# Weights halved in larger parts in the first batches, and small work of three engines put at the same maxima

## The chip, the cores and the metric

The kernel runs on one core of a Trainium2 chip. Its time is device microseconds (us) of one execution; the runs of the kernel before gave a median of 715.28 us (three runs, 712.98 to 716.14). One further execution was recorded by the profiler, and all rows below are of that one. PE is the matrix engine, DVE the vector engine, ACT the scalar engine, POOL the GpSimd engine, and SP issues most of the DMAs. A row that begins with PEld is a weight load of PE.

## The reference

A gated cross-attention block followed by a mixture-of-experts layer, on 16 batches of 128 x 512:

```python
x = x + tanh(g_xattn) * xattn(layernorm(x), ctx, ctx, gamma)   # 8 heads of 16 rows, 512 x 512 scores each
x = x + tanh(g_ffn) * ffn(layernorm(x), ...)                   # down, top 2 of 8 experts, shared expert, up, core
```

In the attention, for each batch and head: `softmax(q^T k / 4) v`, summed over 512 keys. All inputs are float32, and the kernel splits each operand of a product into a high and a low float16 part, so that weights come from DRAM as float32 and are halved into `whi` (the float16 value) and `wlo` (the rest) on the chip before the second layer uses them.

## The kernel before

The program has two stages. The attention runs over 16 batches in windows: window w is the call `body(ck, w)` of each engine, w from -1 to 17, with windows 4 to 13 in a hardware loop of five turns with two windows each. The expert layer follows and is not touched by the change.

In window w, **PE** computes for batch w the scores in natural layout (`nat`, 16 pairs of products, k = 0 to 15, two PSUM buffers), from which **DVE** takes the 16 row maxima (`mx`, line 716). For the batch whose maxima are known PE computes the transposed scores into three PSUM banks (`ring`, line 557), **ACT** takes their exponentials into `P` (line 641), and PE multiplies these with the values into `pv` (line 570). Per maximum k there are two `ring` tiles, one `nat` pair and half a step of `pv`. PE's order is `pe_jobs`; a step is two maxima. The matrix of maxima is turned (`m`, line 580, twice a window, once for each group of four heads), read by ACT (`mrow`, line 651), and written by a small DMA of ACT's queue into the row of `QS` that the `ring` products of that group then use. `vt` (line 589) turns the context into values: two `ring` tiles, which ACT copies into `VT` (line 660). After the last `pv` of a group ACT copies the sums out (`U`, line 619).

DVE does its small work between maxima, after the k that `PLACED` names: `stats` and `aggr` (mean and variance for the next batch, lines 691 and 694), `recip` (`rc`, line 705), `xstats` and `xaggr` (the same of the finished rows, lines 697 and 701).

**POOL** takes its jobs from `pool_jobs` in order: the numerator of batch w-2 (`na`, `nb`, `num`), keys and queries of batch w+1 (`kh`, `kl`, then seven for the queries, `ql` last), the norm of batch w-3 (`xnegm` to `x1t`), one part of the weights (`whi` line 806, `wlo` line 810; 1,600 columns each window), and `att`, `x1` of batch w-2. Weights come in from `in_wall` into two buffers in turn (`XA`, `u`), one load of 800 KB a window.

**SP** issues DMAs in the order of its `body`, and a wait in it holds up all that follows. Within window w: `x` of w+2; `U` to DRAM (`den_scratch`); weights; the sums back in another layout (`dc`, which `recip` on DVE waits for); `xr`; context of w+2 (it waits for `vt`); `khl` to DRAM (`k_scratch`) and back as `KS`; `rc` out; `qhl` to DRAM and back as `QS`; `rd`; then, before the change, the finished rows (`u_rows`, `x_rows`) and the second group's `KS` and `QS`. The first `nat` of the next window waits for these stacks.

Semaphores count jobs in the planned order, so an engine that waits for a POOL job waits for all POOL jobs ahead of it too.

Of the kernel before, what the change touches and what calls it, by code (L numbers as in the profile page):

```python
# [24 lines left out]
ALU = mybir.AluOpType  # L25
# [4 lines left out]
B, D, L = 16, 128, 512  # L30
# [19 lines left out]
NCOL = C_UP + 2 * L  # L50
WCH = NCOL // B

# [179 lines left out]
def attention(nc, c, keep, sb, ps, sem, x, ctx_kv, gx, gf, gamma, wall, const, ones, x1s, us, sq, sk, sd):  # L232
# [6 lines left out]
    wst = [v[:, :, :].rearrange("p t q -> p (t q)")[:, 0:WCH] for v in (XA, u)]  # L239

# [51 lines left out]
    def pe_jobs(w):  # L292
        jobs = []
        for s in range(STEPS):
            t, n = divmod(STEPS * w + s - BEHIND, STEPS)
            before, m = divmod(STEPS * w + s - BEHIND - 1, STEPS)
            for half in range(2):
                if 0 <= t < B:
                    jobs += [("st", t, n, 2 * half), ("st", t, n, 2 * half + 1)]
                if w < B:  # L300
                    jobs.append(("nat", w, 2 * s + half))
                if 0 <= before < B and m % 4:
                    jobs.append(("pv", before, m, half))
# [27 lines left out]
    def dve_small(w):  # L331
# [3 lines left out]
               ([(w - 2, "recip")] if B <= w < B + 2 else [])  # L335

    def pool_jobs(w):
        jobs = []
        if 2 <= w < B + 2:
            jobs += [(w - 2, n) for n in ("na", "nb", "num")]  # L340
        if w + 1 < B:
            keys, queries = ("kh", "kl"), ("negm", "veps", "rstd", "rs", "qf", "qh", "ql")
            jobs += [(w + 1, n) for n in (("rstd",) if w < 0 else keys + queries)]
        if w >= 3:
            jobs += [(w - 3, n) for n in ("xnegm", "xveps", "xrstd", "u", "x1t")]
        if 0 <= w < B:
            jobs += [(w, "whi"), (w, "wlo")]
        if 2 <= w < B + 2:
            jobs += [(w - 2, "att"), (w - 2, "x1")]
        return jobs  # L350

    for w in range(-1, B + 3):
# [11 lines left out]
        if 0 <= w < B:  # L364
            t_wl[w % 2].plan(w)
            for g in range(2):
                t_m[g].plan(w)
# [28 lines left out]
    def sync(sp, tail):  # L396
# [29 lines left out]
        def load_weights(ck, n):  # L426
            ck.wait(t_pool, n - 2, "wlo")
            sp.dma_start(wst[n % 2], wall[:, bass.ds(ck.index(n) * WCH, WCH)]).then_inc(t_wl[n % 2].sem, 16)

        def body(ck, w):  # L430
# [13 lines left out]
            if t >= 0:  # L444
                ck.wait(t_ev, t, 1)
                for g in range(2):
                    r = DH * (1 - g)
                    sp.dma_start(sd[ck.index(t), 0].rearrange("(j g) q -> g j q", g=2)[g], U[g][r:P:32, :]).then_inc(t_ds.sem, 16)
            if 2 <= w < B - 1:
                load_weights(ck, w + 1)  # L450
            if t >= 0:
# [278 lines left out]
    def gpsimd(pool, tail):  # L730
        pool.memset(minus_half[:, :], -0.5).then_inc(t_vt.sem, 1)
        def job(ck, b, what):
# [71 lines left out]
            elif what == "whi":  # L804
                ck.wait(t_wl[i], b)
                done(pool.tensor_copy(whi[:, bass.ds(ck.index(b) * WCH, WCH)], wst[i]))
            elif what == "wlo":
                ck.wait(t_pool, b, "whi")
                cols = bass.ds(ck.index(b) * WCH, WCH)
                done(pool.tensor_tensor(wlo[:, cols], wst[i], whi[:, cols], ALU.subtract))  # L810

# [87 lines left out]
def ffn(nc, c, keep, sb, ps, sem, ends, x1s, us, bcol, b2, rw, rb, upb, coreb, const, out):  # L899
# [1268 lines left out]
    def gpsimd(pool):  # L2168
# [38 lines left out]
        def rest():  # L2207
# [30 lines left out]
        return {(1, "whi"): output_bias, (B - 3, "xnegm"): some(("uhp", 0), ("uhp", 1)),  # L2238
                (B - 2, "att"): some(("uhp", 2), ("uhp", 3))}, rest
# [25 lines left out]
```

## Time and profile before

| | |
|---|---|
| median of three runs | 715.28 us (712.98 to 716.14) |
| the profiled execution | 710.11 us, span 708.3 us |
| busy in the span | PE 93%, ACT 75%, DVE 72%, POOL 66% |
| attention, first to last maximum | 14.05 to 344.9 us |
| a window of the loop | 20.71 us |

The span begins with the first instruction. Busy shares are means over two stages: in the attention DVE, ACT, PE and POOL are all near full, and in the expert layer PE alone is. A timeline row gives start, duration, engine, line, operation, output and input tiles and the count of equal instructions merged into the row; in brackets stands how long the engine idled before it and what ended that.

### The profile page before, as it was taken

What the parts mean: (1) busy time and instruction counts of PE and PEld (TensorE: products, weight loads), DVE (VectorE), ACT (ScalarE), POOL (GpSimd) and SP (SyncE); (2) the same over time, 40 slices, a digit from 0 to 9 for tenths busy, and PEclk for the clock granted to TensorE, in tenths of its full rate; (3) what the DMA queues carried; (4) which work ended last, traced back from release to release, by engine and by line L of the source; (5) the groups of instructions that cost most, each with busy time, mean ns of one, the idle gap of its engine ahead of it and who ended that gap; (6) DMA issues with size and microseconds to landing.
All of it is one profiled execution on the core that took longest, in us unless ns stands there. A gap on an engine that the chain in (4) does not pass through costs nothing.

```text
span 708.3 us, 20683 instructions
## 1 busy us (share of the span) xinstructions
PE 658.9 (93%) x6005; PEld 352.0 (50%) x6005; DVE 513.1 (72%) x859; ACT 531.0 (75%) x1125; POOL 466.0 (66%) x464
## 2 busy tenths in 40 slices
PE   1799999999999999999999998879999999999998
PEld 0122223223333332322345554458999999998744
DVE  3989999999999999999779675574443444344466
ACT  2399999889999999999888567358677777777411
POOL 3557698888888988895947622504665675675722
PEclk9999999999999999999999999999999999999999
DMA  6646575666666556656235652549989779686587
GB/s 197 219 140 197 188 247 174 198 210 203 193 211 222 181 190 212 192 176 191 96 118 169 231 177 99 182 106 162 167 122 134 117 124 123 101 117 95 60 285 258
DMA packets 128177, 120.15 MB, mean 170 GB/s; under 512 B 64101, under 2 KB 97637, under 8 KB 128105
## 3 DMA queue, kind: packets, MB, share of 16 engines
q1 hardware_dynamic: 114680, 104.09, 50.4%
q0 software_dynamic: 12192, 14.16, 13.2%
q10 hardware_dynamic: 1232, 0.98, 0.4%
q8 instruction: 40, 0.66, 0.4%
q14 instruction: 33, 0.26, 0.1%
HBM read 60.25 MB, written 49.10 MB: 154 GB/s over the span
## 4 chain that ended last, share of the span: by engine, by line
PE 69%; DVE 11%; issue 6%; DMA 5%; POOL 3%; ACT 2%; SPq 1%; another core or an unknown queue 1%; DVEq 0%; POOLq 0%; ACTq 0%
PE EH L1331 23%; PE Y L1331 15%; PE pv L570 13%; PE ring L557 8%; DVE mx L716 7%; PE nat L545 5%; ACT P L641 2%; DVE statx L697 1%; POOL y_sums L2229 1%; DMA dc<-den_scratch 1%; PE ring L589 1%; DMA k_scratch<-khl 1%; DMA QS<-q_scratch 1%; PE ring L580 1%
## 5 line engine op out<-in xcount | busy, mean ns | idle before, releaser
L716 DVE TENSOR_REDUCE mx<-nat 128x2 f32<-128x1024 f32 x256 | 296.5, 1212 | 20.7 <-PE nat L545 19.7
L641 ACT ACTIVATE P<-ring 128x512 f32<-128x512 f32 x512 | 279.2, 602 | 18.0 <-PE ring L557 8.0
L2229 POOL DMA_INDIRECT y_sums<-ysb,to x74 | 124.1, 1677 | 90.7 <-DVE ysb L2163 73.3
L570 PE MATMUL pv<-P,VT 128*32 128x256 f32 x2048 | 157.6, 391 | 0.4
L545 PE MATMUL nat<-KS,QS 48*128 48x512 f16 x512 | 111.0, 395 | 24.8 <-DMA QS<-q_scratch 14.4
L557 PE MATMUL ring<-QS,KS 49*128 49x512 f16 x512 | 123.0, 390 | 8.1 <-ACT P L641 7.9
L1331 PE MATMUL EH<-XA,whi 128*128 128x256 f16 (+1 forms) x688 | 104.4, 258 | 0.0
L1331 PE MATMUL Y<-whi,u 128*128 x592 | 104.0, 273 | 0.1
L2113 DVE TENSOR_TENSOR u<-X,u 128x512 f16<-128x512 f32 x62 | 42.7, 689 | 65.0 <-ACT u L1737 65.0
L570 PEld LDWEIGHTS pv<-P,VT 128*32 128x32 f32 x2048 | 43.9, 108 | 90.5 <-issue 43.2
L557 PEld LDWEIGHTS ring<-QS,KS 49*128 49x128 f16 x512 | 32.2, 93 | 110.6 <-ACT P L641 93.9
L1331 PE MATMUL EH<-XA,wlo 128*128 128x256 f16 (+1 forms) x344 | 84.4, 258 | 0.0
L1331 PE MATMUL Y<-wlo,u 128*128 x296 | 80.7, 273 | 0.0
L1731 ACT ACTIVATE X<-EH,bcur 128x256 f32<-128x256 f32 x124 | 63.2, 560 | 16.4 <-PE EH L1331 10.0
L1331 PEld LDWEIGHTS EH<-XA,whi 128*128 x688 | 63.9, 98 | 5.8
L1331 PEld LDWEIGHTS Y<-whi,u 128*128 128x128 f16 x592 | 57.9, 98 | 7.0 <-issue 0.3
L545 PEld LDWEIGHTS nat<-KS,QS 48*128 48x128 f16 x512 | 25.9, 94 | 38.6 <-DVE mx L716 21.2
L1737 ACT CAST u<-X 128x512 f16<-128x512 f32 x62 | 38.3, 618 | 5.2
L1331 PEld LDWEIGHTS EH<-XA,wlo 128*128 x344 | 33.7, 98 | 2.9
L1331 PEld LDWEIGHTS Y<-wlo,u 128*128 128x128 f16 x296 | 28.9, 98 | 3.2
L1745 ACT CAST uh<-Y 128x256 f16<-128x256 f32 x16 | 6.0, 372 | 31.2 <-PE Y L1580 31.2
L1713 ACT ACTIVATE X<-EH,bcur 128x128 f32<-128x128 f32 x48 | 18.1, 456 | 13.5 <-PE EH L1331 6.9
(282 smaller groups left out, 1036.0 us busy)
## 6 DMA issues: line engine op xcount, KB each, us to landing
XA<-in_wall SPq DMA_DIRECT2D x8, 800.0 KB, 4.4
u<-in_wall SPq DMA_DIRECT2D x8, 800.0 KB, 4.3
QS<-q_scratch SPq DMA_DIRECT2D x64, 96.0 KB, 2.5
KS<-k_scratch SPq DMA_DIRECT2D x62, 96.0 KB, 2.2
X<-in_x SPq DMA_DIRECT2D x16, 256.0 KB, 2.9
q_scratch<-qhl SPq DMA_DIRECT2D x16, 256.0 KB, 2.1
xr<-in_x SPq DMA_DIRECT2D x16, 256.0 KB, 3.7
rd<-den_scratch SPq DMA_DIRECT2D x16, 256.0 KB
```

Source lines behind the costliest of these rows:

```text
L545: m = pe.matmul(nat[k % 2][:, a, :], QS[i][r, g, n, q0:q0 + P], KS[i][r, g, n, :], start=True, stop=True)
L557: pe.matmul(ring[place[key] % 3][:, :], KS[i][r, g, n, lb * P:lb * P + P], QS[i][r, g, n, :], start=True, stop=True).then_inc(t_ring.sem, 1)
L570: m = pe.matmul(pv[32 * j:32 * j + 32, q], VT[i][:, lb, g, j, :], Pb[4 * (s % 2) + j][:, q], start=(lb == 0 and half == 0), stop=(lb == 3) ...
L580: pe.transpose(ring[place[key] % 3][0:16, 0:P], mx[:, g, :, :].rearrange("p a k -> p (a k)"), ident).then_inc(t_ring.sem, 1)
L641: act.activation(Pb[4 * (s % 2) + j][:, :], bank[:, :], ACT.Exp).then_inc(t_use.sem, 1)
L716: dve.tensor_reduce(mx[:, k // 8, :, k % 8], nat[k % 2][:, :, :], AX.X, ALU.max).then_inc(t_max.sem, 1)
L1331: m = pe.matmul(dst, l, r, start=first and n == 0, stop=last and n == 2, skip_group_check=skip)
L1713: m = act.activation(af[j % 2][:, tile, 0:P], EH[j % 2][:, 0, tile * P:(tile + 1) * P], ACT.Gelu, bias=bcur[:, j % 2, tile:tile + 1], scal ...
L1731: m = act.activation(af[j % 2][:, tile, :], EH[j % 2][:, n, s * BLK:(s + 1) * BLK], ACT.Gelu, bias=bcur[:, j % 2, tile:tile + 1], scale=bc ...
L1737: act.copy(ah[j % 2][:, 2 * n:2 * n + 2, :], af[j % 2][:, 2 * n:2 * n + 2, :]).then_inc(t_ah.sem, 1)
L2113: dve.tensor_tensor(al[j % 2][:, 2 * n:2 * n + 2, :], af[j % 2][:, 2 * n:2 * n + 2, :], ah[j % 2][:, 2 * n:2 * n + 2, :], ALU.subtract).th ...
L2229: pool.indirect_dma_start(out=ysum[:, :], out_offset=bass.IndirectOffsetOnAxis(ap=to[:, j % 2, a:a + 1], axis=0), in_=ysb[j % 2][:, a, :], ...
```

## The change

The 25,600 columns of weights are no longer cut into 16 parts of 1,600 but into 18: parts 0 to 4 have 1,600, 1,920, 1,920, 1,600 and 1,920 columns, parts 5 to 17 have 1,280. POOL halves part 0 in window 0, parts 1, 2 and 3 in window 1 (part 1 between keys and queries), part 4 in window 2, and part w+2 in window w after that. The weights of a window stand ahead of the norm job (`xnegm` ...) instead of behind it. SP loads two parts in window 1 and two in window 2, and stores the finished rows behind the second group's stacks. On PE the first `m` of a window and the two `vt` move; on DVE `stats`, `aggr`, `xstats` and `xaggr` move.

```diff
-WCH = NCOL // B
+FEW = (1600, 1920, 1920, 1600, 1920)
+WCH = (NCOL - sum(FEW)) // (B - 3)
...
-            if s == 0 and 1 <= w <= B:
-                jobs.append(("m", w - 1, 1))
-            if s == 1 and w < B:
-                jobs += [("vt", w, 0), ("vt", w, 1)]
-            if s == 4 and w < B:
-                jobs.append(("m", w, 0))
+                if s == 1 and half == 0 and 1 <= w <= B:
+                    jobs.append(("m", w - 1, 1))
+                if s == 1 and w < B:
+                    jobs.append(("vt", w, half))
+                if s == 4 and half == 1 and w < B:
+                    jobs.append(("m", w, 0))
...
+    def chunks(w):
+        n = {0: [0], 1: [2, 3], 2: [4]}.get(w, [w + 2])
+        return [(k, part) for k in n for part in ("whi", "wlo")]
...
-            jobs += [(w + 1, n) for n in (("rstd",) if w < 0 else keys + queries)]
+            jobs += [(w + 1, n) for n in (("rstd",) if w < 0 else keys)]
+            if w == 1:
+                jobs += [(1, "whi"), (1, "wlo")]
+            jobs += [(w + 1, n) for n in queries if w >= 0]
+        if 0 <= w < B:
+            jobs += chunks(w)
         if w >= 3:
             jobs += [(w - 3, n) for n in ("xnegm", "xveps", "xrstd", "u", "x1t")]
-        if 0 <= w < B:
-            jobs += [(w, "whi"), (w, "wlo")]
...
+            if w == 2:
+                load_weights(ck, 4)
             if 2 <= w < B - 1:
-                load_weights(ck, w + 1)
+                load_weights(ck, w + 3)
...
             if w == 1:
                 load_weights(ck, 2)
+                load_weights(ck, 3)
...
+            if b < B:
+                stack(ck, b, 1, 1)
+                stack(ck, b, 1, 0)
             if s >= 0:
                 ck.wait(t_pool, s, "u")
...
-            if b < B:
-                stack(ck, b, 1, 1)
-                stack(ck, b, 1, 0)
...
-        PLACED = {1: ("stats",), 2: ("aggr",), 5: ("recip",), 6: ("xstats",), 7: ("xaggr",)}
+        PLACED = {0: ("stats",), 1: ("aggr",), 5: ("recip",), 8: ("xstats",), 9: ("xaggr",)}
```

How this moves instructions shows at three places. On DVE, window 3 (written out ahead of the loop) stood thus; `stats` and `mv` are `stats` and `aggr`, `statx` and `mvx` are `xstats` and `xaggr`:

```order
L691 BN_STATS stats<-X 128x6
L716 TENSOR_REDUCE mx<-nat 128x2
L694 BN_AGGR mv<-stats 128x2
L716 TENSOR_REDUCE mx<-nat 128x2 x3
L705 RECIPROCAL rc<-dc 128x32
L716 TENSOR_REDUCE mx<-nat 128x2
L697 BN_STATS statx<-ao 128x6
L716 TENSOR_REDUCE mx<-nat 128x2
L701 BN_AGGR mvx<-statx 128x2
L716 TENSOR_REDUCE mx<-nat 128x2 x8
```

and stands thus after the change:

```order
L711 BN_STATS stats<-X 128x6
L736 TENSOR_REDUCE mx<-nat 128x2
L714 BN_AGGR mv<-stats 128x2
L736 TENSOR_REDUCE mx<-nat 128x2 x4
L725 RECIPROCAL rc<-dc 128x32
L736 TENSOR_REDUCE mx<-nat 128x2 x3
L717 BN_STATS statx<-ao 128x6
L736 TENSOR_REDUCE mx<-nat 128x2
L721 BN_AGGR mvx<-statx 128x2
L736 TENSOR_REDUCE mx<-nat 128x2 x6
```

`stats` now follows maximum 0 instead of 1, and `xstats` follows maximum 8 instead of 6. On PE, in window 1 from maximum 1's `pv` on, the order was

```order
L570 MATMUL pv<-P,VT 32x256 x8
L580 MATMUL ring<-cst,mx 16x128
L557 MATMUL ring<-QS,KS 128x512 x2
L545 MATMUL nat<-KS,QS 128x512 x2
L570 MATMUL pv<-P,VT 32x256 x4
L557 MATMUL ring<-QS,KS 128x512 x2
L545 MATMUL nat<-KS,QS 128x512 x2
L570 MATMUL pv<-P,VT 32x256 x4
L589 MATMUL ring<-cst,X 128x128 x4
```

and is now

```order
L590 MATMUL pv<-P,VT 32x256 x8
L577 MATMUL ring<-QS,KS 128x512 x2
L565 MATMUL nat<-KS,QS 128x512 x2
L590 MATMUL pv<-P,VT 32x256 x4
L600 MATMUL ring<-cst,mx 16x128
L609 MATMUL ring<-cst,X 128x128 x2
L577 MATMUL ring<-QS,KS 128x512 x2
L565 MATMUL nat<-KS,QS 128x512 x2
L590 MATMUL pv<-P,VT 32x256 x4
L609 MATMUL ring<-cst,X 128x128 x2
```

The turning of the maxima (`ring<-cst,mx`) has moved one maximum back, and the two turnings of the context (`ring<-cst,X`) now have a maximum between them. On SP, in window 1, the context and the weights were followed by the keys:

```order
L424 DMA X<-in_ctx_kv 128x512
L428 DMA XA<-in_wall 128x1600
L476 DMA k_scratch<-khl 128x1024
L477 DMA k_scratch<-khl 128x512
L404 DMA KS<-k_scratch 48x2x512 x2
```

and are now

```order
L440 DMA X<-in_ctx_kv 128x512
L445 DMA XA<-in_wall 128x1920
L445 DMA u<-in_wall 128x1600
L496 DMA k_scratch<-khl 128x1024
L497 DMA k_scratch<-khl 128x512
L420 DMA KS<-k_scratch 48x2x512 x2
```

Ahead of the keys of batch 2 stand now 3,520 columns of weights instead of 1,600.

## Rows read from the trace of the kernel before

**Rows 1.** Window 9: busy us (instructions) of PE, PEld, DVE, ACT, POOL; clock; DMA.

```profile
206.41:227.12 20.71, 19.95 (x202) 6.47 (x205) 19.84 (x22) 19.33 (x42) 18.40 (x22) 1.00 0.62 202
```

**Rows 2.** Timeline of DVE in window 9, from maximum 4 on.

```profile
206.41 2.36 DVE L716 TENSOR_REDUCE mx<-nat 128x2 f32<-128x1024 f32 x2 [0.76 <-PE nat L545]
208.69 0.34 DVE L705 RECIPROCAL rc<-dc 128x32 f32<-128x32 f32 x1
...
210.02 0.68 DVE L697 BATCH_NORM_STATS2 statx<-ao 128x6 f32<-128x512 f32 x1
...
223.15 0.68 DVE L691 BATCH_NORM_STATS2 stats<-X 128x6 f32<-128x512 f32 x1
...
227.12 2.36 DVE L716 TENSOR_REDUCE mx<-nat 128x2 f32<-128x1024 f32 x2 [0.75 <-PE nat L545]
```

**Rows 3.** Timeline of ACT over the same stretch.

```profile
207.30 4.04 ACT L641 ACTIVATE P<-ring 128x512 f32<-128x512 f32 x7 [0.25 <-PE ring L557]
...
213.59 0.27 ACT L651 ACTIVATE mrow<-ring 16x128 f16<-16x128 f32 x1 [0.29 <-PE ring L580]
...
221.19 0.58 ACT L619 COPY U<-pv 128x512 f32<-128x512 f32 x1
...
223.28 0.27 ACT L651 ACTIVATE mrow<-ring 16x128 f16<-16x128 f32 x1
...
225.99 0.77 ACT L660 COPY VT<-ring 128x128 f32<-128x128 f32 x4
```

**Rows 4.** Timeline of POOL over the same stretch.

```profile
210.80 1.16 POOL L796 TENSOR_TENSOR qhl<-qf,qhl 128x512 f16<-128x512 f32 x1
212.07 0.23 POOL L756 TENSOR_SCALAR lnx<-mvx 128x1 f32<-128x1 f32 x1
...
215.63 1.52 POOL L806 CAST whi<-u 128x1600 f32 x1
217.37 3.23 POOL L810 TENSOR_TENSOR wlo<-u,whi 128x1600 f32 x1 [0.23 <-POOL whi L806]
```

**Rows 5.** DMA issues of SP over the same stretch.

```profile
216.38 0.38 SPq L491 DMA_DIRECT2D u_rows<-un  x1
...
217.71 0.89 SPq L404 DMA_DIRECT2D KS<-k_scratch  x2
...
221.99 1.33 SPq L448 DMA_DIRECT2D den_scratch<-U  x2
```

**Rows 6.** Timeline of DVE, maximum 4 of window 3 and of window 15.

```profile
80.45 2.36 DVE L716 TENSOR_REDUCE mx<-nat 128x2 f32<-128x1024 f32 x2 [0.76 <-PE nat L545]
...
330.37 2.36 DVE L716 TENSOR_REDUCE mx<-nat 128x2 f32<-128x1024 f32 x2 [0.82 <-PE nat L545]
```

**Rows 7.** DMA issues of SP in windows 1 and 2.

```profile
38.95 0.43 SPq L428 DMA_DIRECT2D XA<-in_wall  x1
...
47.02 0.81 SPq L404 DMA_DIRECT2D KS<-k_scratch  x2
...
58.53 0.34 SPq L454 DMA_DIRECT2D dc<-den_scratch  x1
```

**Rows 8.** Timeline of PE, the first `nat` of window 2.

```profile
54.33 0.39 PE L545 MATMUL nat<-KS,QS 48*128 48x512 f16 x2 [1.02 <-DMA QS<-q_scratch]
```

**Rows 9.** Busy times as in rows 1, in the stretch of window 1 with the fullest DMA.

```profile
40.00:42.00 2.00, 2.00 (x24) 0.45 (x23) 2.00 (x3) 1.73 (x5) 1.83 (x4) 1.00 1.06 378
```

**Rows 10.** DMA issues of the page, one line: count, KB each, median us to landing.

```profile
u<-in_wall SPq DMA_DIRECT2D x8, 800.0 KB, 4.3
```

**Rows 11.** Timeline of DVE: `recip` of window 2, and `xstats` after the last maximum.

```profile
62.39 0.34 DVE L705 RECIPROCAL rc<-dc 128x32 f32<-128x32 f32 x1
...
346.95 0.69 DVE L697 BATCH_NORM_STATS2 statx<-ao 128x6 f32<-128x512 f32 x1 [2.06 <-POOL ao L753]
```

**Rows 12.** DMA packets of ACT's queue between 227.20 and 227.50 us: packets, MB, share.

```profile
q10 hardware_dynamic: 18, 0.00, 6.4%
```

**Rows 13.** Timeline of PE, first `ring` products of the second group, windows 9 to 10.

```profile
228.69 0.39 PE L557 MATMUL ring<-QS,KS 49*128 49x512 f16 x2
```

More of the change, by code:

```diff
@@ L50 @@
 NCOL = C_UP + 2 * L
-WCH = NCOL // B
+FEW = (1600, 1920, 1920, 1600, 1920)
+WCH = (NCOL - sum(FEW)) // (B - 3)
+assert sum(FEW) + (B - 3) * WCH == NCOL
 PARTS = 3
@@ L238, in attention @@
     ct = [X[:, 2 + i, :] for i in range(2)]
-    wst = [v[:, :, :].rearrange("p t q -> p (t q)")[:, 0:WCH] for v in (XA, u)]
+    wst = [v[:, :, :].rearrange("p t q -> p (t q)") for v in (XA, u)]
     def stacks(i):
@@ L335, in dve_small, with chunk @@
                ([(w - 2, "recip")] if B <= w < B + 2 else [])
+    def chunks(w):
+        n = {0: [0], 1: [2, 3], 2: [4]}.get(w, [w + 2])
+        return [(k, part) for k in n for part in ("whi", "wlo")]
+    def chunk(ck, n):
+        if n < len(FEW):
+            return slice(sum(FEW[:n]), sum(FEW[:n + 1])), FEW[n]
+        return bass.ds(sum(FEW) + (ck.index(n) - len(FEW)) * WCH, WCH), WCH
     def pool_jobs(w):
@@ L364, in attention @@
         if 0 <= w < B:
-            t_wl[w % 2].plan(w)
+            for n in {0: (0, 1), 1: (2, 3), 2: (4,)}.get(w, (w + 2,)):
+                t_wl[n % 2].plan(n)
             for g in range(2):
@@ L427, in load_weights @@
             ck.wait(t_pool, n - 2, "wlo")
-            sp.dma_start(wst[n % 2], wall[:, bass.ds(ck.index(n) * WCH, WCH)]).then_inc(t_wl[n % 2].sem, 16)
+            cols, many = chunk(ck, n)
+            sp.dma_start(wst[n % 2][:, 0:many], wall[:, cols]).then_inc(t_wl[n % 2].sem, 16)
         def body(ck, w):
@@ L805, in job @@
                 ck.wait(t_wl[i], b)
-                done(pool.tensor_copy(whi[:, bass.ds(ck.index(b) * WCH, WCH)], wst[i]))
+                cols, many = chunk(ck, b)
+                done(pool.tensor_copy(whi[:, cols], wst[i][:, 0:many]))
             elif what == "wlo":
                 ck.wait(t_pool, b, "whi")
-                cols = bass.ds(ck.index(b) * WCH, WCH)
-                done(pool.tensor_tensor(wlo[:, cols], wst[i], whi[:, cols], ALU.subtract))
+                cols, many = chunk(ck, b)
+                done(pool.tensor_tensor(wlo[:, cols], wst[i][:, 0:many], whi[:, cols], ALU.subtract))
         def body(ck, w):
@@ L862, in free_hosts @@
     def free_hosts(eng):
-        eng.wait_ge(t_pool.sem, t_pool.at[B - 2, "wlo"])
+        eng.wait_ge(t_pool.sem, t_pool.at[B, "wlo"])
         eng.wait_ge(t_ring.sem, t_ring.at[B - 1, "vt", 1])
     def free_weights(eng):
-        eng.wait_ge(t_pool.sem, t_pool.at[B - 1, "wlo"])
+        eng.wait_ge(t_pool.sem, t_pool.at[B + 1, "wlo"])
     def free_last(eng):
@@ L2236, in rest @@
                 pool.tensor_tensor(*summands(n), ALU.add).then_inc(t_pool.sem, 1)
-        return {(1, "whi"): output_bias, (B - 3, "xnegm"): some(("uhp", 0), ("uhp", 1)),
+        return {(2, "whi"): output_bias, (B - 3, "xnegm"): some(("uhp", 0), ("uhp", 1)),
                 (B - 2, "att"): some(("uhp", 2), ("uhp", 3))}, rest
```

## The prediction

> **What bounds the kernel now.** I read the busy times by window first, then the timelines of the four engines over one turn of the loop, then the DMA issues of the first windows. The expert layer behind the attention is left alone by the change, so only the attention's end can move.
>
> A window of the loop takes 20.71 us: maximum 4 begins at 206.41 and again at 227.12 [rows 2]. In it PE is busy 19.95 us, DVE 19.84, ACT 19.33 and POOL 18.40 [rows 1], so no engine has much to spare and the waits tell more than the shares. DVE waits once, 0.75 us, for the scores of maximum 4 [rows 2]; what it must do is 20.71 - 0.75 = 19.96 us. ACT waits twice, 0.25 us for the `ring` tile behind the values' copies and 0.29 us for the turned maxima [rows 3]; its work, with the small gaps between instructions, is 20.71 - 0.54 = 20.17 us. POOL has next to no slack: `ql` ends at 211.96 and the norm's first job starts at 212.07, and the weights' second half waits 0.23 us for the first and nothing else [rows 4]. So POOL would hold the window near 20.7 us even if the others sped up.
>
> The waits come from extras at different places. ACT's lie at maxima 0 to 4: the copy of `U` at 221.19, `mrow` at 223.28, four copies to `VT` in 0.77 us at 225.99 [rows 3]. They hold PE up through the three `ring` banks, and DVE runs dry before maximum 4. DVE's own extras come next, `rc` 0.34 and `statx` 0.68 us between maxima 5 and 7 [rows 2]. With two `nat` buffers they hold PE up in turn, and then ACT waits 0.29 us for PE's `m` behind maximum 9. Each engine makes up its delay while another has its own.
>
> The first windows are bound otherwise. In window 1, SP issues the weights at 38.95, then the keys, and goes on at 47.02 when the keys have landed in DRAM [rows 7]; the stacks so come late, and PE waits 1.02 us at the first product of window 2 [rows 8].
>
> **The change part by part.** POOL, windows 3 to 15: the weights take 217.37 + 3.23 - 215.63 = 4.97 us for 1,600 columns [rows 4], so 1,280 take 0.8 of it, 3.98: 0.99 us less, at most 19.72 us a window. That frees the others; it shortens nothing by itself.
>
> DVE and PE, the same windows: `stats` behind maximum 0 lies beside ACT's copy of `U`, `xstats` behind 8 beside the other copy. `vt` in two pieces leaves a pair of `ring` tiles between them, so ACT always has one to read, and PE reaches `m` behind maximum 9 without DVE's delay. Both ACT waits go, and ACT's 20.17 us becomes the floor, above DVE's 19.96 and POOL's 19.72. I add 0.08 us for hand-overs that stay: 20.25 a window. The bounds are 20.17 and the present 20.71. From maximum 4 of window 3 at 80.45 to that of window 15 at 330.37 are twelve windows, 249.92 us [rows 6], so 249.92 - 12 x 20.71 = 1.4 us are lost beside the regular window. The new order puts `u_rows` and `x_rows` behind the second stacks, 217.71 - 216.38 = 1.33 us of SP's time ahead of the sums' DMA [rows 5]. At 221.99 that one goes out 0.22 us after `U` is done (221.19 + 0.58) [rows 3, 5], so where SP is late already, in windows 3 to 5, it gets later. I take 2.0 us there, between 1.4 and 1.4 + 1.33 = 2.7. Twelve windows: 12 x 20.25 + 2.0 = 245.0, which is **-4.9 us**.
>
> Window 1: ahead of the keys of batch 2 stand now 3,520 columns, 1,920 more (983 KB). SP also waits for part 1 to be halved before it issues part 3, but the DMA engines have part 2 to move meanwhile. At the fullest rate of that window, 378 GB/s [rows 9], the addition takes 983 / 378 = 2.6 us; it is at least 0 if idle queues take it, and at most 1.2 x 4.3 = 5.2 if it costs as much as a load by itself [rows 10]. The stacks already are what window 2 waits for [rows 8], so nothing hides it: **+2.6 us**. POOL's extra halving there lies in its waits for the statistics and for `U` and costs nothing; if that cover were too short, POOL's na would start late, beside the same shifted window.
>
> Window 2: SP loads 3,200 columns ahead of `dc` and the keys, 1,600 more (819 KB), 819 / 378 = 2.2 us [rows 9], at most 4.3 [rows 10], at least 0. `dc`, issued at 58.53, had landed when DVE took it at 62.39 without a wait [rows 7, 11]; by how much is not shown. `dc` 2.2 us later stops DVE for 0 to 2.2, of which 0.75 falls into its wait at the next maximum 4. Between 0 and 1.45 I take **+1.0 us**, nearer the upper end, since the stacks of window 3 wait behind the same loads.
>
> The row of maxima of the second group is written by ACT's queue, now one maximum and one copy later: two exponentials at 4.04 / 7 = 0.58 us and half of the 0.77 us for `VT` [rows 3], some 1.5 us. In the loop its DMA goes out near 223.6, behind `mrow` [rows 3]; its packets move between 227.20 and 227.50 [rows 12], when the weights issued just after it are nearly through, and PE needs it at 228.69 [rows 13]. The weights then are a fifth shorter, so it should come no later: 1.2 us of cover, cost 0, at most 0.3 a window if its way keeps the 3.9 us from 223.6 to 227.5.
>
> The Trainium skill, DMA: Bandwidth & Descriptors, section Queues, rings and completion order, says that a DMA engine takes turns between the queues that have work, packet by packet. Rows 12 disagree: ACT's small DMA waited 3.6 us while SP's queue moved weights. By the page the row would be early even in window 2, with its two loads; by the trace it is 2.2 us later there, 0.6 past its need, and the sum would be 0.6 higher where `dc` does not cover it already. The trace decides, and I leave it within window 2's bound.
>
> After the last maximum, `xstats` waited 2.06 us for POOL [rows 11], whose weights are shorter and now ahead of the norm. PE's products still set that end: **-0.3 us**, between 0 and -1.
>
> Sum: -4.9 + 2.6 + 1.0 - 0.3 = -1.6 us. The profiled execution took 710.11 us (span 708.3), so 708.5; the runs' median stands 5.2 above it, and 715.28 - 1.6 = **713.7 us**.
>
> **Rivals.** The early loads are hidden. The queues stand nearly still after the burst in window 1 for some microseconds, and `xr` and context loads could give way. Then -4.9 - 0.3 - 0.8 (windows 3 to 5 as before) = -6.0: 709.3. Against it speaks PE's wait for the stacks [rows 8].
>
> The early loads cost their full length (slower). In windows 1 and 2 one SP queue carries the weights ahead of the keys; each added load costs its landing time, 5.2 and 4.3 - 0.75 us [rows 10], while the loop gains 4.9 and the end 0.3: +3.55, 718.8. It decides from 5.2 us on for the two windows together. For it speaks that 800 KB, keys and context took from 38.95 to 47.02 [rows 7]; against it, that landing has a fixed part, which is paid once.
>
> The window stays. If PE's hand-overs and not ACT bind, maxima go at PE's pace, 19.95 us busy without its stalls [rows 1], and the window falls to 20.6 only: 12 x 0.11 = 1.3 gained less 0.6 of SP, +2.6 +1.0: +2.9, 718.2. PE's many short waits for ACT's exponentials speak against it.
>
> **How the numbers follow.** No change can be told within 0.5%, 3.6 us: 711.7 to 718.9. My forecast has 0.47, its own range 711 to 716; hidden loads 0.27; full loads 0.12; the window stays 0.14. Faster: the hidden case and a fifth of the forecast's, 0.36; slower: half of the full loads and a little of the window that stays, 0.09; same 0.55. The range of 708.5 to 718.5 leaves out about 2 in 10.
>
> **What would show it.** Right: maximum 4 comes every 20.2 to 20.3 us, ACT's waits of 0.25 and 0.29 us gone, POOL idling some 0.5 us a window before na or the norm; the first `nat` of window 2 at about 57 and maximum 4 of window 3 at about 84. Wrong: windows still at 20.6 or more, or window 2 starting at 54, or `rc` waiting for `dc` in every turn, which would say that SP's order, not ACT, is the new bound.

## The result and the profile after

| | before | after |
|---|---|---|
| median of 42 runs each | 715.2 us (710.29 to 720.63) | 717.5 us (711.71 to 722.22) |
| the profiled execution | 710.11 us, span 708.3 | 719.4 us, span 717.5 |
| first to last maximum ends | 344.90 us | 350.54 us |
| behind the last maximum | 363.4 us | 367.0 us |

The ratio is 1.0032, interval 1.0017 to 1.0048: the change costs 2.3 us where 1.6 were to be gained. The profiled executions lie 9.3 us apart (5.6 up to the last maximum, 3.7 behind it) and so show more than the medians; a second profile of each, below, shows which part belongs to the kernels.

Timeline of DVE after, maximum 4 of windows 2, 3, 4, 5 and 15 (start, duration, and in brackets the idle time before); windows 3 and 15 answer to [rows 6].

```profile
66.13 1.23 DVE L736 TENSOR_REDUCE mx<-nat 128x2 f32<-128x1024 f32 x1 [0.42 <-PE nat L565]
...
86.08 2.36 DVE L736 TENSOR_REDUCE mx<-nat 128x2 f32<-128x1024 f32 x2 [0.24 <-PE nat L565]
...
106.31 1.23 DVE L736 TENSOR_REDUCE mx<-nat 128x2 f32<-128x1024 f32 x1 [0.33 <-PE nat L565]
...
130.68 1.23 DVE L736 TENSOR_REDUCE mx<-nat 128x2 f32<-128x1024 f32 x1 [0.35 <-PE nat L565]
...
336.01 1.23 DVE L736 TENSOR_REDUCE mx<-nat 128x2 f32<-128x1024 f32 x1 [0.26 <-PE nat L565]
```

Two delays stand in these rows. Maximum 4 of window 3 is 5.6 us later than before (86.08 for 80.45). From window 3 to window 15 the same 249.9 us pass as before, though the last nine windows take 20.52 us each for 20.75: all that these and the other windows gain is lost between 106.31 and 130.68, 24.4 us for 21.0 before.

The first delay, in the DMA issues of SP in window 1, answering to [rows 7]:

```profile
39.80 0.43 SPq L445 DMA_DIRECT2D XA<-in_wall  x1
40.27 1.06 SPq L445 DMA_DIRECT2D u<-in_wall  x1
...
41.85 0.43 SPq L497 DMA_DIRECT2D k_scratch<-khl  x1
49.08 0.81 SPq L420 DMA_DIRECT2D KS<-k_scratch  x2
...
50.41 0.43 SPq L497 DMA_DIRECT2D q_scratch<-qhl  x1
54.93 0.81 SPq L420 DMA_DIRECT2D QS<-q_scratch  x2
```

From the issue of the last part of the keys' write to SP's next issue 7.2 us pass (before, from 40.83 to 47.02, 6.2), and 4.5 for the queries' write. Before, these were 2.35, from 48.34 to

```profile
50.69 1.80 SPq L404 DMA_DIRECT2D QS<-q_scratch  x2
```

PE after, as in [rows 8]:

```profile
57.66 0.61 PE L565 MATMUL nat<-KS,QS 48*128 48x512 f16 x2 [3.87 <-DMA QS<-q_scratch]
```

The two products take 0.61 us, before 0.39. Busy times as in [rows 1], the third column from the end being the granted clock:

```profile
58.00:64.00 6.00, 6.00 (x39) 1.62 (x37) 4.26 (x5) 2.70 (x7) 5.13 (x9) 0.50 0.83 274
```

TensorE was granted 0.50, its 1.2 GHz level, from 57.2 to 64.0 us: 39 matmuls in 6 us, 64 before. So the products start 3.3 us late, but maximum 4 of the window comes 6.0 late (66.13 for 60.12). Of both, 0.5 us stood there already at maximum 4 of window 1 (39.93 for 39.45).

The second delay, SP's issues at the end of its round for window 3:

```profile
99.01 0.43 SPq L516 DMA_DIRECT2D x_rows<-ao  x1
99.49 0.97 SPq L1230 DMA_DIRECT2D y_sums<-zs  x2
100.50 2.67 SPq L1233 DMA_DIRECT2D y_sums<-zs  x4
...
104.34 1.35 SPq L465 DMA_DIRECT2D den_scratch<-U  x2
...
107.11 0.34 SPq L473 DMA_DIRECT2D dc<-den_scratch  x1
```

Six zero fills (L1230, L1233) stand ahead of the sums' DMA (`den_scratch`). It goes out 2.0 us before maximum 4 of window 4. In the profile of before it went out 3.8 us before that maximum (at 101.03), behind the same six fills:

```profile
97.23 1.33 SPq L448 DMA_DIRECT2D den_scratch<-U  x2
```

After the change DVE waits for `dc`, and PE for DVE:

```profile
111.63 0.35 DVE L725 RECIPROCAL rc<-dc 128x32 f32<-128x32 f32 x1 [2.96 <-DMA dc<-den_scratch]
```
```profile
113.12 0.39 PE L565 MATMUL nat<-KS,QS 48*128 48x512 f16 x2 [2.58 <-DVE mx L736]
114.24 0.39 PE L565 MATMUL nat<-KS,QS 48*128 48x512 f16 x2 [0.52 <-DVE mx L736]
```

Here too the clock falls at once (24 matmuls in 3.2 us, for 38 to 40 in three other profiles that show the full clock there):

```profile
115.40:118.60 3.20, 3.20 (x24) 0.56 (x17) 2.96 (x4) 1.46 (x3) 1.01 (x3) 0.50 0.59 190
```

The regular windows, answering to [rows 1 to 3]: two windows' busy times, and ACT's one long wait in the first.

```profile
213.32:233.98 20.66, 19.83 (x202) 6.44 (x205) 20.00 (x21) 19.34 (x41) 18.47 (x23) 1.00 0.63 200
233.98:254.36 20.38, 19.73 (x202) 6.38 (x205) 19.89 (x22) 19.35 (x41) 16.74 (x21) 1.00 0.62 191
```
```profile
215.60 0.60 ACT L661 ACTIVATE P<-ring 128x512 f32<-128x512 f32 x1 [0.31 <-PE ring L577]
```

Both waits of [rows 3] are gone, but in some windows another of 0.3 us stands at a later exponential; a window without it takes 20.38. The view prints no wait of ACT in that window, and yet ACT idles 20.38 - 19.35 = 1.03 us in it, in pieces too short to be printed.

### The profile page after: what moved, and what is told of

It reads as the page before. It is cut to its first block, busy times and chain, and to the rows that moved or that the text cites. A ratio compares the mean times of both kernels' runs of the same rounds, so it can differ in the third digit from the quotient of the medians.

```text
span 717.5 us, 20699 instructions
## 1 busy us (share of the span) xinstructions
PE 662.2 (92%) x6005; PEld 352.2 (49%) x6005; DVE 514.3 (72%) x859; ACT 531.9 (74%) x1125; POOL 465.6 (65%) x468
## 4 chain that ended last, share of the span: by engine, by line
PE 64%; DMA 14%; POOL 7%; DVE 4%; ACT 4%; issue 4%; SPq 3%; ACTq 0%; DVEq 0%; POOLq 0%
PE EH L1352 21%; PE Y L1352 14%; PE pv L590 12%; PE ring L577 8%; PE nat L565 4%; DMA k_scratch<-khl 3%; DMA QS<-mrow 3%; ACT P L661 2%; DMA q_scratch<-qhl 2%; DMA y_sums<-ysb,to 2%; DMA QS<-q_scratch 2%; POOL wlo L831 1%; POOL y_sums L2250 1%; SPq L420 1%; DVE mx L736 1%
## 5 line engine op out<-in xcount | busy, mean ns | idle before, releaser
L736 DVE TENSOR_REDUCE mx<-nat 128x2 f32<-128x1024 f32 x256 | 297.8, 1213 | 22.9 <-PE nat L565 22.2
L590 PE MATMUL pv<-P,VT 128*32 128x256 f32 x2048 | 159.7, 396 | 0.4
L565 PE MATMUL nat<-KS,QS 48*128 48x512 f16 x512 | 114.6, 400 | 27.1 <-DMA QS<-q_scratch 18.0
L769 POOL TENSOR_TENSOR ao<-tn,rd 128x512 f32<-128x512 f32 x16 | 20.8, 1303 | 28.4 <-DMA rd<-den_scratch 28.4
L2184 DVE TENSOR_TENSOR ysb<-Y,gcur 128x512 f32<-128x512 f32 x29 | 20.0, 688 | 13.8 <-PE Y L1352 9.5
```

Of the source, the lines that this page charges most:

```text
L565: m = pe.matmul(nat[k % 2][:, a, :], QS[i][r, g, n, q0:q0 + P], KS[i][r, g, n, :], start=True, stop=True)
L590: m = pe.matmul(pv[32 * j:32 * j + 32, q], VT[i][:, lb, g, j, :], Pb[4 * (s % 2) + j][:, q], start=(lb == 0 and half == 0), stop=(lb == 3) ...
L736: dve.tensor_reduce(mx[:, k // 8, :, k % 8], nat[k % 2][:, :, :], AX.X, ALU.max).then_inc(t_max.sem, 1)
L769: done(pool.tensor_tensor(ao[i][:, :], tn[:, :], rd[:, :], ALU.mult))
L2184: dve.tensor_tensor(ysb[j % 2][:, :, :], EY[j % 2], gcur[:, j % 4, :].unsqueeze(2).broadcast_to([P, 2, LAT]), ALU.mult).then_inc(t_dve.sem, 1)
```

## The experiments

Every run, in us. "Into 2" is the time from maximum 4 of window 1 to that of window 2, "4" from window 4's to window 5's, "3 to 15" the twelve windows of the sum, "regular" the mean of the last nine of these; each is a difference of two starts of DVE's rows. (The texts written ahead name some of these stretches by the window in which they end.)

| run | ratio to before | into 2 | 4 | 3 to 15 | regular | last maximum ends | behind it |
|---|---|---|---|---|---|---|---|
| before, shown | | 20.67 | 20.97 | 249.92 | 20.75 | 344.90 | 363.4 |
| e8 before again | (one run) | 20.32 | 23.52 | 251.67 | 20.76 | 347.37 | 365.3 |
| after, shown | 1.0032 (1.0017 to 1.0048) | 26.20 | 24.37 | 249.93 | 20.52 | 350.54 | 367.0 |
| e0 after again | 1.0033 (1.0009 to 1.0057) | 20.76 | 22.91 | 248.96 | 20.58 | 345.93 | 367.6 |
| e1 | 1.0118 (1.0087 to 1.0149) | 19.95 | 24.76 | 257.90 | 21.31 | 352.94 | 366.6 |
| e2 | 1.0077 (1.0050 to 1.0105) | 24.51 | 27.06 | 254.56 | 20.69 | 354.17 | 365.6 |
| e3 | 1.0105 (1.0071 to 1.0138) | 24.57 | 23.81 | 254.41 | 21.09 | 354.04 | 366.1 |
| e4 | 1.0108 (1.0071 to 1.0146) | 27.58 | 25.64 | 250.68 | 20.47 | 356.02 | 366.6 |
| e5 | 0.9988 (0.9968 to 1.0009) | 20.49 | 21.44 | 250.80 | 20.86 | 345.88 | 363.9 |
| e6 | 0.9999 (0.9973 to 1.0024) | 20.59 | 27.29 | 256.14 | 20.80 | 350.73 | 365.1 |
| e7 | 1.0005 (0.9977 to 1.0033) | 26.31 | 20.43 | 245.12 | 20.44 | 345.15 | 366.4 |
| e9 | 0.9923 (0.9894 to 0.9951) | 20.18 | 20.67 | 247.11 | 20.54 | 342.53 | 368.4 |
| e10 | 0.9908 (0.9876 to 0.9939) | 20.85 | 20.47 | 246.29 | 20.46 | 341.25 | 365.9 |
| e11 | 0.9899 (0.9871 to 0.9927) | 20.30 | 20.49 | 246.12 | 20.45 | 341.69 | 364.8 |
| e12 | 0.9966 (0.9948 to 0.9984) | 20.32 | 20.71 | 248.56 | 20.71 | 344.15 | 369.2 |
| e13 | 0.9976 (0.9957 to 0.9995) | 20.59 | 24.88 | 250.75 | 20.58 | 346.35 | 367.2 |

Four theories stood at the start: the early loads (with the clock's fall that they cause), SP's new order of the stores, SP's fills, and the placement itself.

**Both kernels again: e0 and e8.** No edit.

> The changed kernel once more, unaltered. If the late start of window 2 (maximum 4 at 66.1 us, 6.1 later than before, half of it at a granted clock of 0.5) and the long window 4 (24.4 us, rc waiting 3.0 for dc) belong to the program, both come again within 1 us and the ratio is again about 1.003. If they belong to the one profiled execution, at least one of them is gone and the profiled time is nearer to 715.

> The kernel before once more, for a second profiled execution. The profile shown took 710.1 us, 5 below the median of its runs, with one stretch of 3.4 us at half the granted clock. If executions differ by such stretches and by what PE waits for ahead of them, this one shows more of them (in window 2, window 4 or the experts' part) and takes 713 to 717 us, with 365 us or more behind the last maximum for 363.4. If the 5 us are spread evenly over the run, the stretches are the same and every window is longer by some 0.1 us.

Of e0's two alternatives each came half: the ratio is 1.0033, window 4 is long again, but window 2 is not. PE's wait was 1.27 us this time and the clock stayed; PE and busy times of e0:

```profile
55.49 0.39 PE L565 MATMUL nat<-KS,QS 48*128 48x512 f16 x2 [1.27 <-DMA QS<-q_scratch]
```
```profile
58.00:64.00 6.00, 4.76 (x49) 1.37 (x41) 5.74 (x7) 4.93 (x13) 5.44 (x9) 1.00 0.94 319
```

So the 5.4 us between 26.20 and 20.76 are two ways in which one program runs. They part at the queries' write, for which SP waited 4.5 us in the profile of after. There the DMA view from 52.23 to 54.92 us, in 40 slices of 0.067 us, has

```profile
GB/s 274 0 0 0 0 0 0 0 0 0 0 0 0 0 0 0 0 0 0 0 0 0 15 0 15 0 15 15 0 15 15 15 15 0 0 0 0 0 0 0
q8 instruction: 1, 0.02, 3.6%
```

One packet of 16 KB, of the kind that the view calls `instruction`, begins at 52.23 and takes 1.54 us (3.6% of 16 engines' 2.69 us). From 52.34 to 53.76 nothing else moves; then the last nine packets of the queries' write follow, to 54.46, and at 54.93 SP goes on. In e0 the write was through at 52.13, ahead of that packet (52.30), and SP went on at

```profile
52.48 1.15 SPq L420 DMA_DIRECT2D QS<-q_scratch  x2
```

The other profiles agree. In after, e2, e3 and e7, all with both loads ahead of the keys, the write ends behind the 16 KB packet, `QS` goes out at 54.6 to 54.9, and "into 2" is 24.5 to 26.3 us. In the eleven others (all but e4, below) the write is through ahead of it, and `QS` goes out at 50.0 to 52.5. That this packet holds up the DMA engine on which the last packets wait is read from these times; no run moves the packet.

The same holds for the kernel before: in e8, DVE waits 1.28 us for `dc` in window 4 (0.16 in the profile shown), PE then 0.90 and 1.11, and the clock falls. DVE, PE and busy times of e8:

```profile
105.39 0.35 DVE L705 RECIPROCAL rc<-dc 128x32 f32<-128x32 f32 x1 [1.28 <-DMA dc<-den_scratch]
```
```profile
106.89 0.39 PE L545 MATMUL nat<-KS,QS 48*128 48x512 f16 x2 [0.90 <-DVE mx L716]
108.60 0.39 PE L545 MATMUL nat<-KS,QS 48*128 48x512 f16 x2 [1.11 <-DVE mx L716]
```
```profile
109.80:113.00 3.20, 3.20 (x21) 0.56 (x17) 2.30 (x2) 1.47 (x4) 2.88 (x4) 0.50 0.52 169
```

That made the window 23.52 for 20.97. A wait alone does not settle it: in e13 (below) PE waits 1.96 and 0.52 us in window 4 and the clock stays at 1.00; it falls at 120.3, after a wait of 1.67 for the queries' stack. e8 took 714.56 us, within its expectation, and 365.3 behind the last maximum. Behind it the sixteen profiles take 363.4 to 369.2 us, in no order that follows the edits: the profile of before that the prediction was made on has the shortest.

**The placement alone, and SP's order: e1, e3, e6.** e1 is the kernel before with

```diff
+ PE: m behind the first products of step 1, vt in two pieces
+ DVE: {0: stats, 1: aggr, 5: recip, 8: xstats, 9: xaggr}
+ POOL: whi, wlo ahead of xnegm, xveps, xrstd, u, x1t
```

> The kernel before with only the new places of the small work: the two halves of vt, m, stats, aggr, xstats and xaggr, and POOL's halving ahead of the norm. The weights' parts, SP's order and the loads are as before. If ACT's 20.17 us is the floor, as the prediction has it, maximum 4 comes every 20.25 us and windows 3 to 15 take 12 x 20.25 + 1.4 = 244.4 us for 249.9: ratio 0.992 to 0.994. If the hand-overs between the engines stay (the window of 20.5 seen after the change), 12 x 20.5 + 1.4 = 247.4: ratio 0.996 to 0.998. By both, maximum 4 of window 2 is near 60.0 with the clock at 1.0.

Both missed: 1.0118. The regular window is 21.31 us, and DVE waits 6.6 us for `dc` in five of these nine windows. What e1 lacks of the change is SP's order: `xstats` behind maximum 8 and the halving ahead of the norm make POOL's `x1t` late, and e1's SP waits for it ahead of the second stacks. e3 puts that order alone into the changed kernel:

```diff
+            if s >= 0: (u_rows, x_rows)
             if b < B:
                 stack(ck, b, 1, 1)
                 stack(ck, b, 1, 0)
-            if s >= 0: (u_rows, x_rows)
```

> The changed kernel with u_rows and x_rows back ahead of the second stacks. If their place costs SP's 1.3 us ahead of the sums' DMA, as the prediction has it, window 4 shortens by 1.3 or more and the ratio falls to 0.999 to 1.001. If POOL's x1t, which the change puts behind the halving, is by now too late for that place, SP waits for it ahead of the second stacks, dc comes late and single windows of 21 to 23 us stand in the loop as in the first placement run: ratio 1.008 to 1.013.

The second alternative: 1.0105. SP's issues of e3 around one of the long windows, and what DVE then does:

```profile
225.80 0.38 SPq L511 DMA_DIRECT2D u_rows<-un  x1
227.22 0.37 SPq L513 DMA_DIRECT2D x_rows<-ao  x1
227.96 0.89 SPq L420 DMA_DIRECT2D KS<-k_scratch  x2
...
231.94 1.33 SPq L465 DMA_DIRECT2D den_scratch<-U  x2
```
```profile
237.84 0.35 DVE L725 RECIPROCAL rc<-dc 128x32 f32<-128x32 f32 x1 [1.55 <-DMA dc<-den_scratch]
```

SP stands 0.8 us more than its usual 0.2 between the stores, until `x1t` is done (225.80 + 0.38 to 227.22), everything behind them is late, the granted clock falls to 0.50 from 241.6 to 245.0, and the window takes 22.96. The new place of the stores is what makes the late norm bearable; it is no cost. e6 gives e1 this order and so is the changed kernel with equal parts of the weights:

```diff
 (e1)
+ u_rows, x_rows behind the second stacks
```

> The first placement run with the one edit that it lacked: u_rows and x_rows behind the second stacks, as in the changed kernel. So it is the changed kernel without its larger and smaller parts. If the stores' wait for x1t was the loss of that run, the windows of 21 to 23 us from window 9 on are gone (20.4 to 20.6), and if the early loads are what the changed kernel lost, maximum 4 of window 2 is near 60.5, with the ratio at 0.994 to 0.998. If the parts of the weights are needed for the shorter window (POOL at 20.7 us of work), windows stay at 20.7 and over and the ratio is 1.000 or more.

The windows of 22.8 and 23.2 us in the loop go and window 2 is on time without the early loads, but window 4 takes 27.29, and the ratio is 0.9999: between the two alternatives. The regular window is 20.80, no shorter than before's 20.75, as the second alternative has it; without the fills it is 20.54 with the equal parts (e9) and 20.44 and 20.45 with the unequal ones (e7, e11), and 20.52 and 20.58 in the changed kernel as it is. One profile each does not tell whether the unequal parts gain anything in the loop. For window 4 what is left is the fills.

**PE's order alone: e5.** The kernel before with PE's lines of e1 and stats, aggr behind maxima 0 and 1; nothing else.

> The kernel before with only PE's new order (the two halves of vt, the places of m) and stats and aggr behind maxima 0 and 1; xstats, xaggr, POOL's order, SP's order and the weights' parts stay. The first placement run lost 7 us, with u_rows and x_rows waiting for POOL's x1t ahead of the second stacks. If that wait alone made the loss, this run has no window over 22 us after window 5, its regular window is 20.4 to 20.6 and the ratio 0.994 to 0.998. If PE's new order is what makes ACT's row of maxima late, windows of 22 to 23 us come again and the ratio is 1.005 or more.

0.9988, no measurable gain, and neither alternative. Eight of its last nine windows take 20.1 to 20.6, so ACT's row is not late. One, from 143.60, takes 24.32: `rc` waits 0.96, PE 0.58 and 1.11, and the granted clock is 0.50 from 150 to 156. With the fills moved (e10, below) that window takes 20.49; one profile each, so this is a hint and not shown.

**The parts alone: e2.** The changed kernel with the old tables of PE and DVE.

> The changed kernel with the old places of vt, m, stats, aggr, xstats and xaggr: what is left is the weights' parts, their loads, and SP's order. If the early loads ahead of the keys and SP's order are what costs, maximum 4 of window 2 is again near 66 and that of window 5 some 8 later than before, and with windows of 20.7 it never comes back: ratio 1.008 to 1.012. If the placement is what costs, window 2 and window 4 are as before and the ratio is 0.998 to 1.001.

The first alternative: 24.51 into window 2, 27.06 in window 4, a regular window of 20.69, and a ratio of 1.0077, just under its range. A fifth less of POOL's halving shortens no window.

**The fills: e7, e12.** Five of the six fills leave window 3, in the changed kernel (e7) and in the kernel before (e12):

```diff
             if w == 3:
                 sp.wait_ge(t_vt.sem, 4)
+            if w == B - 1:
                 tail["spare zeros"]()
                 for n in range(3):
                     tail["zeros"](ck, n)
```

> The changed kernel with five of the six zero fills that SP issues at the end of window 3 moved to window 15. If SP's lateness there makes the long window 4 (22.9 and 24.4 us in the two profiles, rc waiting for dc), that window falls to 20.5 or less and the clock stays at 1.0 in it: 2.5 to 4 us less than the changed kernel, ratio 0.998 to 1.000. If the lateness comes from the loads of window 2, window 4 stays at 22 us or more and the ratio near 1.003.

> The kernel before with nothing changed but the five zero fills moved to window 15. If the fills cost the kernel before as much as the changed one (its second profile had a window 4 of 23.5 us), window 4 is 20.6, windows 5 and 6 fall from 21.5 to 20.7 and the ratio is 0.994 to 0.997; the new order of PE then gives the rest of the 0.9908 seen with both. If the fills hurt only with the new order, the ratio is 0.998 to 1.000.

Window 4 falls to 20.43 in e7. The sums' DMA goes out 4.7 us ahead of maximum 4 (105.69) for 2.0, and DVE has no wait at `rc`:

```profile
100.99 1.33 SPq L465 DMA_DIRECT2D den_scratch<-U  x2
```
```profile
107.96 0.34 DVE L726 RECIPROCAL rc<-dc 128x32 f32<-128x32 f32 x1
```

The twelve windows take 245.12 us. The fills are the cause of the long window: with them it is 22.9 to 27.3 us in after, e0, e6 and e13, without them 20.4 to 20.7 in e7, e9 and e11. Whether they act by SP's time or by the 896 KB that the five move is not separated. The ratio, 1.0005, is at the edge of the first alternative's range, and its interval overlaps the changed kernel's, so by the times alone it would not be told. In the kernel before they cost 0.34% as well: the first alternative of e12, though windows 5 and 6 fall to 20.85 and 21.03 and not to 20.7. They are not the change's doing; the change lets SP come to the sums' DMA later.

**The early loads: e4, e13, e11.** Part 3 in window 1 and part 5 in window 2, in e4 behind the first stack of the keys:

```diff
             if side == 1:
                 stack(ck, b, 0, 1)
+                if w in (1, 2):
+                    load_weights(ck, 2 * w + 1)
```

> The changed kernel with the second load of window 1 (part 3) and of window 2 (part 5) issued behind the first stack of the keys and not ahead of the keys. If those loads hold the keys up and PE's wait then brings its clock down, the first nat of window 2 starts at 54 to 55 us for 57.7, the clock stays at 1.0 there and maximum 4 is near 60.5 for 66.1: 5 us less than the changed kernel, ratio 0.995 to 0.998. If the bytes and not their place cost, nat starts at 57 again and the ratio stays near 1.003. If SP's order of the stores is what costs, window 4 stays at 24 us whatever window 2 does.

The first two alternatives missed: 1.0108. Window 4 is long, 25.64 us, as the third has it, but by e7 the fills make it so and not the stores. The load ahead of the keys is one of 1,920 columns for 3,520, yet the keys land no earlier; the second load then lies ahead of the queries. PE of e4:

```profile
60.27 0.61 PE L566 MATMUL nat<-KS,QS 48*128 48x512 f16 x2 [6.46 <-DMA QS<-q_scratch]
```

The place decides, but not as thought: behind the keys' stack is worse. What the keys' write waits for, the kernel before shows. Busy times with DMA share and GB/s at the end, while SP waits from 41.26 to 47.02 for that write, and SP's DMA packets between 44.36 and 46.67 us:

```profile
44.00:46.00 2.00, 1.76 (x21) 0.61 (x20) 2.00 (x3) 2.00 (x5) 1.85 (x3) 1.00 0.08 30
46.00:48.00 2.00, 2.00 (x21) 0.56 (x24) 1.41 (x2) 1.78 (x5) 2.00 (x1) 1.00 0.03 10
```
```profile
q1 hardware_dynamic: 24, 0.06, 6.2%
```

6.2% is one of 16 DMA engines, busy all the time. The others are through; this one still moves its last rows of the weights, up to 45.67, and then its part of the keys. Its last packet goes at 46.66, and SP goes on 0.36 us later. So the wait is for one engine that is behind, with the keys behind the weights in its queue, and fifteen stand idle meanwhile. Why it is behind, no run shows. In e4 one engine moves weights to 47.97 and keys to 48.96 us, and SP goes on at 49.36: fewer columns ahead of the keys, and yet no earlier. e11 and e13 put 1,600 columns where before had them and the second load, 1,920 columns, directly behind the keys' write; e11 also moves the fills as e7 does.

```diff
-FEW = (1600, 1920, 1920, 1600, 1920)
+FEW = (1600, 1920, 1600, 1920, 1920)
...
+                    if side == 1 and w in (1, 2):
+                        load_weights(ck, 2 * w + 1)
                     if side == 1:
                         stack(ck, b, 0, 1)
```

> The changed kernel with five zero fills moved to window 15, and in windows 1 and 2 a first load of 1,600 columns as before and the second load (1,920 columns) directly behind the keys' write, in the time in which SP waits for that write to land. If the bytes ahead of the keys are what makes window 2 late, its first nat starts at 54.5 to 55.5 us, the clock stays at 1.0 there, and with windows of 20.4 the ratio is 0.991 to 0.994. If any further load in SP's queue delays the stacks by its length, nat starts at 57 or later, the clock falls as in the changed kernel, and the ratio is 0.998 to 1.002.

> The changed kernel with only the loads of windows 1 and 2 moved (1,600 columns as before, 1,920 behind the keys' write); the zero fills stay in window 3. If the early loads ahead of the keys are what the change lost, window 2 is 20.3 to 20.8 us with the clock at 1.0 and the ratio is 0.994 to 0.997, with a long window 4 (22 us and over) left from the fills. If the fills are the larger loss, window 4 with its fall of the clock keeps the ratio at 0.998 to 1.002.

The first alternative in both, with ratios a little beside it (0.9899 better, 0.9976 worse). SP, PE and busy times of e11:

```profile
40.27 0.43 SPq L445 DMA_DIRECT2D XA<-in_wall  x1
...
41.84 0.43 SPq L496 DMA_DIRECT2D k_scratch<-khl  x1
42.32 0.49 SPq L445 DMA_DIRECT2D u<-in_wall  x1
46.49 0.81 SPq L420 DMA_DIRECT2D KS<-k_scratch  x2
...
51.24 0.81 SPq L420 DMA_DIRECT2D QS<-q_scratch  x2
```
```profile
55.08 0.39 PE L567 MATMUL nat<-KS,QS 48*128 48x512 f16 x2 [0.82 <-DMA QS<-q_scratch]
```
```profile
44.00:46.00 2.00, 1.77 (x20) 0.52 (x16) 2.00 (x2) 1.98 (x5) 1.82 (x3) 1.00 0.97 342
46.00:48.00 2.00, 2.00 (x26) 0.71 (x21) 1.42 (x3) 1.95 (x6) 1.91 (x2) 1.00 0.97 394
...
58.00:64.00 6.00, 6.00 (x64) 1.77 (x65) 6.00 (x8) 5.79 (x15) 5.47 (x9) 1.00 0.96 324
```

The keys' stacks go out at 46.49, not later than before, while from 46 to 48 us the queue moves 394 GB/s. Without a second load it moved 10 in these 2 us before, and 92 in e12: the second load goes through engines that would stand idle for the most part. The queries' stack follows at 51.24, ahead of the 16 KB packet (52.14); the clock stays. e13 keeps the fills and with them a window 4 of 24.88 us: 0.9976. e11 without both: 0.9899.

**What beats both kernels: e9 and e10.** e9 is e6 and e10 is e5, each with the fills moved as in e7.

> The whole placement with equal parts of the weights (no early loads), and five zero fills moved from window 3 to window 15. If window 4 is long by the fills and window 2 by the early loads, both are 20.3 to 20.6 here, no half clock stands before the last maximum, and at 20.5 a window the ratio is 0.992 to 0.995. If the equal parts leave POOL too little room (20.7 us of work a window) and dc late, windows of 21 us and over stay and the ratio is 0.997 to 1.000.

> The kernel before with PE's new order, stats and aggr behind maxima 0 and 1, and five zero fills moved to window 15. If the fills make SP late and SP's lateness makes the long windows 4 to 7 (21.4, 21.2 and 24.3 us in the profile of the run without this move), these fall to 20.3 to 20.6, and the ratio from 0.9988 to 0.993 to 0.996. If the long window 7 there has another cause, it comes again and the ratio stays at 0.997 or more.

e9's 0.9923 is as its first alternative has it, e10's 0.9908 better than either. With e11 they overlap: whether the weights' parts are equal or not, whether xstats moves or not, can't be told from their times. e10 against e12 shows what PE's order with stats and aggr gives by itself: 0.9966 to 0.9908, a regular window of 20.71 to 20.46. What the three share is PE's order and stats, aggr behind maxima 0 and 1, the fills moved, and no second load ahead of the keys.

## Why the prediction was wrong

**Windows 3 to 15, -4.9: the step that failed.** Forecast were 12 x 20.25 + 2.0 = 245.0 us; measured 249.93 and, in e0, 248.96. Both terms failed. The window of 20.25 took 20.52, which is 12 x 0.27 = 3.2 of the 4.9 us missing (in e0 20.58 and all 4.0). The lateness of SP in windows 3 to 5 was priced 2.0. Worked out in the same way it is 249.93 - 12 x 20.52 = 3.7 (in e0 2.0), with 2.96 us of waiting at `rc` and then a fall of the clock that the prediction has no term for. Its origin was given as `u_rows` and `x_rows`, now ahead of the sums' DMA; e3 shows that their old place would be worse, and e7 that the fills behind them are the cause: without these the twelve windows take 245.12. That this equals the forecast is partly luck: the window is 20.44 there for 20.25, and no lateness is left.

**The window itself.** The mechanism was right (the waits of 0.25 and 0.29 us go), the size not. PE's order alone takes the 0.25 away: 20.47 a window in e10. The 0.29 stays there:

```profile
211.22 0.27 ACT L652 ACTIVATE mrow<-ring 16x128 f16<-16x128 f32 x1 [0.29 <-PE ring L581]
```

It goes with `xstats` behind maximum 8 (after, e7, e9, e11), but gives only 0.09 more. The prediction allowed 0.08 us for hand-overs above ACT's 20.17, and a window without any named wait still takes 20.38. The 20.17 counted ACT's short idle pieces as work. They were 20.71 - 19.33 - 0.54 = 0.84 us and are 1.03 now, 0.77 of it in six waits for PE's `ring`: the waiting was in part cut smaller and not removed. The regular window gained 0.17 to 0.31 us (20.58 to 20.44) and not 0.46. What would remove these pieces, and the wait of 0.3 us in some windows, was not tried. That shorter halving shortens nothing by itself was right (e2).

**Window 1, +2.6.** As a delay of the first product the size was about right: from maximum 4 of window 1 to that product it is 17.73 us for 14.89, 2.8 more, and "about 57" holds in four of the five runs that have both loads ahead of the keys (57.4 to 57.7; 55.49 in e0), while ten runs without them have 54.3 to 55.5 or, once, no wait there. The reason given, bytes at 378 GB/s, does not hold: e0 moves the same bytes, and its first product comes 15.14 us after maximum 4 of window 1, 0.25 more than before. What came on top in the other four goes with the queries' write ending behind the 16 KB packet, so the size was luck. Nor was it the whole price: in three of the four PE's first products already ran at half clock, in the fourth the clock fell within a microsecond, and 1.3 to 2.7 us came on top up to maximum 4 of window 2. Up to maximum 4 of window 3 the forecast had +3.6, and before and after as shown have +5.6, before and e0 +2.0.

**Window 2, +1.0.** In the profile of after it is not seen: 19.95 us between maximum 4 of window 2 and of window 3, 20.33 before; there the window was late already. In e0, where it was not, it takes 21.32, 0.99 more. DVE waits 0.26 us for `dc`, and PE for ACT's row of maxima, as the prediction's bound on this window has it:

```profile
64.06 0.39 PE L577 MATMUL ring<-QS,KS 49*128 49x512 f16 x2 [1.30 <-DMA QS<-mrow]
```

**The end, -0.3**, was right: `xstats` waits 1.53 us for the 2.06 of [rows 11]. **ACT's row of maxima, 0**, was right within its bound in the loop: PE and its weight loads wait 0.9 and 0.5 us for it in the last nine windows, 0.16 each.

**The rivals.** "The window stays" came nearest in time (718.2 for 717.5) and was half of it: the window went to 20.5, not 20.6, and the rest was window 4 and the clock. "Hidden" is nearly what e0's window 2 did. No rival held the clock's fall. The sum of "hidden" has a slip: windows 3 to 5 as before are 2.0 - 1.4 = 0.6 us less than forecast and not 0.8, which makes it 709.5.

**The base.** The sum was made against an execution 5.1 us under the median of its kernel, which had neither a long wait in window 4 nor a fall of the clock before the last maximum. Delays that the kernel before has in other executions (e8: 2.5 us in window 4) could not be seen in it.

In shares of the ratio: the loads' place costs 0.6% (1.0032 to 0.9976 in e13), some 4 us, and turns the forecast's gain into the loss; with them moved the change stands at -1.7 us, about the forecast. The fills cost 0.8% more there (0.9976 to 0.9899), 0.3% in the kernel before. With the fills moved in both kernels and the loads moved too, e11 against e12, the change gains 0.67%, 4.8 us.

## What to carry to other kernels

Price a wait of TensorE with what follows it: here 1 to 4 us of waiting at one place could bring the clock down and cost up to 3 us more, so moving an engine's order close to such a wait risks more than the wait's length. When an engine waits for a write to land, see how many DMA engines still move data for it: where one is behind and the others stand idle, added bytes belong behind that write, where they cost nothing that showed here, and not ahead of it. Take a second profile of the kernel before, if it can be had, before single microseconds are booked against the first.

## What the runs showed of the hardware

TensorE's clock fell to its 1.2 GHz level (granted 0.50) after waits as short as 0.90 and 1.11 us close together (e8), and 0.58 and 1.11 (e5), but not after one wait of 1.27 in window 2 (e0), nor after 1.96 and 0.52 in window 4 of e13. The same program, run twice, had 26.20 and 20.76 us in one stretch, as the queries' stack went out at 54.93 once and at 52.48 once: in the first the last nine packets of the write it waits for moved only behind a 16 KB packet of the queue called `instruction` (1.54 us from 52.23).

A write to DRAM that took 6.2 us from issue to the next issue was late by one of 16 DMA engines; 0.36 us passed between that engine's last packet and SP's next issue (46.66 and 47.02, kernel before; the same in e4 and e11 within 0.05 us). A load of 983 KB placed into such a wait brought the queue to 394 GB/s from 46 to 48 us (e11; without it 10 before and 92 in e12), and the stretch into window 2 was no longer for it (20.30 us in e11 and 20.59 in e13, 20.67 and 20.32 before).
